# The last convolution batch in eight half-width steps, idle products in a pause, and loads one store earlier

## The chip, the cores and the metric

One Trainium2 chip, eight cores. Each core takes one image of the batch of eight, and they share nothing but memory. The metric is device time in microseconds (us) of the slowest core. Engines: PE is TensorE, DVE is VectorE, ACT is ScalarE, POOL is GpSimd; SP (SyncE) issues nearly all DMAs.

## The reference

```python
# x: (8, 64, 256, 256) f32; w1: (256, 64), w2: (64, 256), cweight: (4, 3, 64, 2)
def _L0_conv_ref(x, w1, b1, w2, b2, cweight):
    h = einsum('bchw,oc->bohw', x, w1) + b1          # 64 -> 256 channels
    h = gelu(h, approximate=False)
    y = einsum('bchw,oc->bohw', h, w2) + b2          # 256 -> 64 channels
    # cut into 4x4 patches; rfft2, times a complex weight per channel, irfft2
    yf = rfft2(patches(y), norm='ortho') * (cweight[..., 0] + 1j * cweight[..., 1])
    return unpatch(irfft2(yf, s=(4, 4), norm='ortho'))
return x + _L0_conv_ref(group_norm(x, G=32), ...)
```

The filter on a 4x4 patch is a circular convolution with its own 16 taps for each channel. The kernel computes it as a small matrix product per channel; what is added last is x itself.

## The kernel before

A core holds its whole image in `image`: 128 partitions, 64 chunks (`CHUNKS`) of 512 columns (`CW`). First x is loaded and its statistics are taken by DVE. Then a main loop runs over 32 couples of two chunks (`COUPLES`). For each couple DVE centres the chunks, PE makes the hidden layer (`mm1`, L409) in PSUM, ACT applies Gelu (L246), PE makes y (`mm2`, L425), ACT copies it with its bias into `ysb` (L256, L260), and DVE transposes it back into `image` with channels and positions swapped (`transpose`, L338).

The convolution comes in 32 groups (`GROUPS`), each with 128 x 1024 results. A group needs the transposed chunks of its batch. Groups 0 to 23 (`IN_BURSTS` = 24) belong to chunks 0 to 47 and run in pairs inside the main loop. Groups 24 to 31 (`SMALLS`) are done by `convolve` (L466): 16 products of 128 columns, each two instructions in the profile. Groups 24 to 27 belong to chunks 48 to 55. Groups 28 to 31 (`FIRST_LAST` to `LAST`) belong to chunks 56 to 63, and can start only when the last chunk of the image is transposed. They are the last batch. Their four results stand in four different PSUM places:

```python
return (hps[:, 0], hps[:, 1], yps[:], zps[:])[n - FIRST_LAST] if n >= FIRST_LAST else zps[:]
```

`add_x` (L346, L349) on DVE adds the original x to a group's result in place, in the buffer where that x was loaded. For groups 24 to 31 that buffer is a part of `image` that is no longer needed. Then SP stores the group (L212; the last one in two halves, L224). A group is 512 KB of loads and 512 KB of stores.

SP's program is one queue written out by hand: for each group n it waits for the add (`z_added`), issues the store, for n of 1 to 20 waits for the store before it and loads the x of group n + 3 into the freed ring buffer, and then issues the loads (L199) that the table `BEHIND` puts behind store n. The table says behind which store the x of groups 24 to 31 is loaded:

```python
BEHIND = {24: 21, 25: 22, 26: 23, 27: 24, 28: 25, 29: 25, 30: 26, 31: 26}
```

PE's order at the end: the last `mm2`, `convolve(27)`, a wait for ACT's last copy of y (`ycopied`) and for the last transposition (`transposed`), then `convolve(28)` to `convolve(31)`. The last one reuses `zps` and so waits until group 27 is added. DVE's order at the end: the last two transpositions, then the adds of groups 27 to 31.

`idle` (L477) is an existing helper: products whose result nobody reads, issued while the statistics are taken.

Of the kernel before, what the change touches and what calls it, by code (L numbers as in the profile page):

```python
# [9 lines left out]
ALU = mybir.AluOpType  # L10
# [4 lines left out]
PATCH = 4  # L15
# [23 lines left out]
GROUPS = IN_BURSTS + len(SMALLS)  # L39
LAST = GROUPS - 1  # L40
FIRST_LAST = LAST + 1 - CL // PART
EVERY = CHUNKS // GROUPS
RING = 4
SUMS = 8
BURST_PAIRS = range(16, 28)
BEHIND = {24: 21, 25: 22, 26: 23, 27: 24, 28: 25, 29: 25, 30: 26, 31: 26}

STAT = 6
FREQS = PATCH * (PATCH // 2 + 1) * 2 * 2
# [5 lines left out]

PIECES = [4] * 15 + [2, 1, 1]
LOADS = [(sum(PIECES[:n]), chunks) for n, chunks in enumerate(PIECES)]
PACED = 24
IDLE = 2
IDLE_MEAN = 3  # L60
# [37 lines left out]
def program(nc, x, xo, smalls, out):  # L98
    ctx = ExitStack()
    with ctx:  # L100
# [67 lines left out]
        def channel(first, chunks, l, rows):  # L168
            return image[rows, first:first + chunks, l * BLK:(l + 1) * BLK]
# [7 lines left out]

        def z_of(n):

            if n < IN_BURSTS:  # L180
                return (yps, zps)[n % NI][:]
            return (hps[:, 0], hps[:, 1], yps[:], zps[:])[n - FIRST_LAST] if n >= FIRST_LAST else zps[:]

        def sum_of(n):

# [5 lines left out]
        @block.sync  # L191
        def _(sp):
            def load(piece):
                first, chunks = LOADS[piece]
                of = slice(first, first + chunks)
                sp.dma_start(image[:, of], x[:, of]).then_inc(x_in[piece % IN_FLIGHT], 16)  # L196

            def load_sums(n):
                sp.dma_start(sum_of(n), xo[:, n]).then_inc(xo_in[n % SUMS], 16)  # L199

            for piece in range(IN_FLIGHT):
                load(piece)
            for piece in range(IN_FLIGHT, len(LOADS)):

                sp.wait_ge(x_in[piece % IN_FLIGHT], 16 * (piece // IN_FLIGHT))
                load(piece)
            for n in range(RING):
                load_sums(n)
            for n in range(LAST):

                sp.wait_ge(z_added, n + 1)
                sp.dma_start(out[:, n], sum_of(n)).then_inc(x_out[n % SUMS], 16)  # L212
                if 1 <= n <= IN_BURSTS - RING:

                    sp.wait_ge(x_out[(n - 1) % SUMS], 16 * ((n - 1) // SUMS + 1))
                    load_sums(n - 1 + RING)
                for later, store in BEHIND.items():

                    if store == n:
                        load_sums(later)  # L220
            for ch in range(CH):

                sp.wait_ge(z_added, LAST + 1 + ch)
                sp.dma_start(out[:, LAST, ch], sum_of(LAST)[:, ch]).then_inc(x_out[LAST % SUMS], 16)  # L224
            for k in range(SUMS):

                sp.wait_ge(x_out[k], 16 * ((LAST + 1) // SUMS + (CH - 1 if k == LAST % SUMS else 0)))

        @block.gpsimd
        def _(pool):  # L230
# [64 lines left out]
        @block.vector  # L295
        def _(dve):
            V = nc.vector

            def gather(out, first, chunks):

                behind = HALF_CHUNK * (first + chunks)
                from_ = HALF_CHUNK * first - (1 if first else 0)
                dve.drain()  # L303
                done = V.bn_aggr(out, stats[:, from_:behind].rearrange("p u s -> p (u s)"))  # L304
                if first + chunks == CHUNKS:
                    done.then_inc(counted, 1)
                dve.drain()

            def condense(first, mark):

                gather(early[:], first, mark - first)
                triple = stats[:, HALF_CHUNK * mark - 1]
                V.memset(triple[:, 0:1], mark * CW)
                V.tensor_copy(triple[:, 1:2], early[:, 0:1])
                V.tensor_scalar(triple[:, 2:3], early[:, 1:2], mark * CW, None, ALU.mult)

            def moments():

                gather(members[:, 0, 1:], MARKS[-1], CHUNKS - MARKS[-1])
                V.tensor_copy(members[0:C, 1], members[C:P, 0])  # L320
                V.tensor_copy(members[C:P, 1], members[0:C, 0])
                dve.drain()
                V.stream_shuffle(members[:, NI:], members[:, 0:NI],
                                 [m ^ 1 for m in range(32)]).then_inc(counted, 1)
                dve.drain()
                V.bn_aggr(group[:], members[:].rearrange("p u s -> p (u s)"))
                dve.drain()
                V.tensor_scalar(var[:], group[:, 1:2], EPS, None, ALU.add).then_inc(var_ready, 1)
                V.tensor_scalar(nmean[:], group[:, 0:1], -1.0, None, ALU.mult).then_inc(nmean_ready, 1)

            def centre(j):
                for c in range(TWO * j, TWO * j + TWO):
                    V.tensor_scalar(image[:, c], image[:, c], nmean[:], None, ALU.add).then_inc(centred, 1)  # L333

            def transpose(j, a):

                dve.wait_ge(ycopied, TWO * j + a + 1)
                V.transpose(turned(TWO * j + a), ysb[:, j % 2, a]).then_inc(transposed, 1)  # L338

            def add_x(n):  # L340

                dve.wait_ge(z_ready, n // NI + 1 if n < IN_BURSTS else n + 1 - IN_BURSTS // NI)
                dve.wait_ge(xo_in[n % SUMS], 16 * (n // SUMS + 1))
                part = sum_of(n)
                if n < LAST:
                    V.tensor_tensor(part, z_of(n), part, ALU.add).then_inc(z_added, 1)  # L346
                else:
                    for i in range(NI):
                        V.tensor_tensor(part[:, i], z_of(n)[:, i], part[:, i], ALU.add).then_inc(z_added, 1)  # L349

            V.memset(nhalf[:], -0.5).then_inc(nhalf_ready, 1)
            V.memset(members[:, :, 0:1], 1.0)
            for piece, (first, chunks) in enumerate(LOADS):
                if first in MARKS:
                    condense(max((0, *(m for m in MARKS if m < first))), first)

                dve.wait_ge(x_in[piece % IN_FLIGHT], 16 * (piece // IN_FLIGHT + 1))
                for c in range(first, first + chunks):
                    done = V.bn_stats(stats[:, HALF_CHUNK * c:HALF_CHUNK * (c + 1)], image[:, c])  # L359
                    if c >= CHUNKS - PACED:  # L360
                        done.then_inc(counted, 1)
            moments()

            dve.wait_ge(nmean_ready, 1)
            centre(0)

            dve.wait_ge(rstd_ready, 1)
            V.tensor_scalar(w1scaled[:, 0:C], w1[:, 0:C], rstd[:], None, ALU.mult).then_inc(w1_scaled, 1)
            V.tensor_scalar(w1scaled[:, C:], w1[:, C:], rstd[:], None, ALU.mult).then_inc(w1_scaled, 1)
            for j in range(1, AHEAD):  # L370
                centre(j)
            for j in range(COUPLES):
                n = IN_BURSTS + j - BURST_PAIRS[-1] - 2
                if IN_BURSTS <= n:
                    add_x(n)
                if j + AHEAD < COUPLES:
                    centre(j + AHEAD)
                transpose(j, 0)
                if j in BURST_PAIRS:
                    k = BURST_PAIRS.index(j)  # L380
                    add_x(NI * k)
                    add_x(NI * k + 1)
                transpose(j, 1)
            for n in range(FIRST_LAST - 1, GROUPS):
                add_x(n)

        @block.tensor
        def _(pe):
# [62 lines left out]
            def convolve(n):  # L451

                first, cl = SMALLS[n - IN_BURSTS]

                pe.wait_ge(transposed, first + SMALL)
                if n < FIRST_LAST:

                    pe.wait_ge(z_added, n)
                if n == LAST:

                    pe.wait_ge(z_added, FIRST_LAST)
                for j in range(PART):
                    m, h = divmod(j, HALVES)
                    for i in range(NI):
                        rows = slice(i * C, (i + 1) * C)
                        last = T.matmul(z_of(n)[h * C:(h + 1) * C, i, m * N:(m + 1) * N], wconv[rows, cl + j],  # L466
                                        channel(first, SMALL, cl + j, rows), start=True, stop=True)
                last.then_inc(z_ready, 1)

            pe.wait_ge(small_in, 16)  # L470
# [42 lines left out]
            for u in range(SETS * BURST_PAIRS[-1] + 10, COUPLES * SETS + LAG):  # L513
# [3 lines left out]
                if (u - LAG) % SETS == SETS - 1:  # L517
                    n += 1
                    convolve(n)

            pe.wait_ge(ycopied, CHUNKS)
            for n in range(FIRST_LAST, GROUPS):
                convolve(n)


# [60 lines left out]
```

## Time and profile before

| | us |
|---|---|
| median of 3 runs | 318.34 (318.22 to 318.91) |
| the profiled execution, its own time | 316.93 |
| its span on the slowest core (core 7) | 315.2 |
| spans of the other cores | 313.3 to 314.8 |
| PE busy, core 7 | 265.8 (84%) |
| DVE busy, core 7 | 165.5 (53%) |
| ACT busy, core 7 | 174.6 (55%) |

The span runs from the first to the last instruction of a core; the execution's own time is 1.7 us longer. All times in the trace are counted from the start of the span. A granted clock of 1.00 is TensorE at 2.4 GHz, 0.50 is 1.2 GHz. The DMA share of a stretch is the mean busy share of the core's 16 DMA engines.

### The profile page before, as it was taken

What the parts mean: (1) busy time and instruction counts of PE and PEld (TensorE: products, weight loads), DVE (VectorE), ACT (ScalarE), POOL (GpSimd) and SP (SyncE); (2) the same over time, 40 slices, a digit from 0 to 9 for tenths busy, and PEclk for the clock granted to TensorE, in tenths of its full rate; (3) what the DMA queues carried; (4) which work ended last, traced back from release to release, by engine and by line L of the source; (5) the groups of instructions that cost most, each with busy time, mean ns of one, the idle gap of its engine ahead of it and who ended that gap; (6) DMA issues with size and microseconds to landing.
All of it is one profiled execution on the core that took longest, in us unless ns stands there. A gap on an engine that the chain in (4) does not pass through costs nothing.

```text
span 315.2 us, 6559 instructions; the slowest of 8 cores (313.3 to 315.2 us)
## 1 busy us (share of the span) xinstructions
PE 265.8 (84%) x2932; PEld 108.6 (34%) x2932; DVE 165.5 (53%) x249; ACT 174.6 (55%) x167; POOL 2.2 (1%) x6
## 2 busy tenths in 40 slices
PE   0200078999999999999999999999999999999971
PEld 0000077733333333333333333333333333344461
DVE  0687989903443333444333366666666655563353
ACT  1200000088787778877778866666666666556610
POOL 0100000100000000000000000000000000000000
PEclk9999999999999999999999999999999999999978
DMA  7999999700000000000000046788778787774686
GB/s 185 309 342 341 341 348 312 266 2 0 2 0 2 0 2 3 0 2 0 2 0 2 2 141 181 252 255 262 272 259 257 257 275 243 241 255 135 203 265 269
DMA packets 12124, 51.11 MB, mean 162 GB/s; under 512 B 1344, under 2 KB 1344, under 8 KB 10176
## 3 DMA queue, kind: packets, MB, share of 16 engines
q1 hardware_dynamic: 11952, 50.34, 49.0%
q8 instruction: 23, 0.38, 0.6%
q10 hardware_dynamic: 144, 0.36, 0.4%
q14 instruction: 5, 0.04, 0.0%
HBM read 33.91 MB, written 16.78 MB: 161 GB/s over the span
## 4 chain that ended last, share of the span: by engine, by line
PE 79%; DMA 13%; DVE 4%; issue 1%; DVEq 1%; SPq 0%; ACT 0%
PE hps L409 35%; PE yps L425 26%; DMA image<-x 13%; PE zps L425 9%; PE yps L446 4%; PE hps L477 2%; DVE stats L359 2%; PE hps L466 1%; PE zps L446 1%; PE zps L466 1%; DVE image L338 1%; DVE image L346 0%; SPq L196 0%; DVEq L303 0%; DVE early L304 0%
## 5 line engine op out<-in xcount | busy, mean ns | idle before, releaser
L246 ACT ACTIVATE hid<-hps,small 128x1024 f32<-128x1024 f32 x127 | 138.8, 1114 | 86.5 <-PE hps L409 86.4
L409 PE MATMUL hps<-image,w1scaled 64*64 64x512 f32 x1016 | 128.0, 592 | 0.0
L338 DVE STREAM_TRANSPOSE image<-ysb 128x512 f32<-128x512 f32 x64 | 64.1, 1049 | 117.8 <-ACT ysb L256 115.3
L425 PE MATMUL yps<-hid,small 64*64 64x512 f32 x768 | 92.8, 589 | 0.0
L409 PEld LDWEIGHTS hps<-image,w1scaled 64*64 64x64 f32 x1016 | 37.4, 133 | 69.8 <-issue 65.1
L425 PEld LDWEIGHTS yps<-hid,small 64*64 64x64 f32 x768 | 29.6, 133 | 52.8 <-issue 51.3
L359 DVE BATCH_NORM_STATS2 stats<-image 128x6 f32<-128x512 f32 x64 | 39.2, 679 | 14.6 <-DMA image<-x 14.6
L477 PE MATMUL hps<-wconv 128*128 128x128 f32 x114 | 18.6, 325 | 29.2 <-DVE stats L359 29.2
L256 ACT ACTIVATE ysb<-yps,small 128x1024 f32<-128x1024 f32 x23 | 25.6, 1111 | 26.7 <-issue 26.7
L425 PE MATMUL zps<-hid,small 64*64 64x512 f32 x256 | 33.2, 589 | 0.0
L477 PEld LDWEIGHTS hps<-wconv 128*128 128x128 f32 x114 | 16.8, 222 | 32.3 <-issue 29.6
L333 DVE TENSOR_SCALAR image<-image,nmean 128x512 f32<-128x512 f32 x64 | 25.9, 446 | 0.0
L346 DVE TENSOR_TENSOR sums<-yps,sums 128x1024 f32<-128x1024 f32 x12 | 14.7, 1225 | 8.4 <-PE zps L446 8.4
L425 PEld LDWEIGHTS zps<-hid,small 64*64 64x64 f32 x256 | 9.8, 133 | 17.7 <-issue 17.7
L446 PE MATMUL zps<-image,wconv 32*32 32x512 f32 (+1 forms) x256 | 15.1, 492 | 0.0
L446 PE MATMUL yps<-image,wconv 32*32 32x512 f32 (+1 forms) x256 | 14.9, 492 | 0.0
L346 DVE TENSOR_TENSOR sums<-zps,sums 128x1024 f32<-128x1024 f32 x12 | 14.6, 1214 | 0.0
L472 PE MATMUL zps<-scaled,small 96*128 96x512 f32 x2 | 2.0, 1128 | 11.6 <-POOL scaled L233 11.6
L256 ACT ACTIVATE ysb<-zps,small 128x1024 f32<-128x1024 f32 x8 | 8.9, 1108 | 0.1
L273 ACT ACTIVATE wconv<-zps,small 128x512 f32<-128x512 f32 x4 | 2.4, 690 | 11.0 <-PE zps L472 11.0
L446 PEld LDWEIGHTS yps<-image,wconv 32*32 32x32 f32 x256 | 4.8, 103 | 10.5 <-issue 9.7
L466 PEld LDWEIGHTS zps<-image,wconv 64*64 64x64 f32 x160 | 4.8, 133 | 2.2 <-issue 2.2
(39 smaller groups left out, 41.7 us busy)
## 6 DMA issues: line engine op xcount, KB each, us to landing
image<-x SPq DMA_DIRECT2D x15, 1024.0 KB, 12.3
sums<-xo SPq DMA_DIRECT2D x24, 512.0 KB, 5.7
out<-sums SPq DMA_DIRECT2D x24, 512.0 KB, 5.9
image<-xo SPq DMA_DIRECT2D x8, 512.0 KB, 6.9
out<-image SPq DMA_DIRECT2D x7, 512.0 KB, 4.2
image<-x SPq DMA_DIRECT2D x1, 512.0 KB, 11.1
image<-x SPq DMA_DIRECT2D x2, 256.0 KB, 7.8
out<-image SPq DMA_DIRECT2D x2, 256.0 KB, 3.8
```

What stands on the lines that cost most here:

```text
L246: nc.scalar.activation(hid[:, u % KEPT], h_of(u), ACT.Gelu, bias=b1[:, u % SETS:u % SETS + 1]).then_inc(gelu_done, 1)
L256: nc.scalar.activation(ysb[:, j % 2], y_of(j), ACT.Identity, bias=b2[:, 0:1]).then_inc(ycopied, TWO)
L273: last = nc.scalar.activation(places[:, n // 2, n % 2], taps, ACT.Copy, scale=sel[:, n:n + 1])
L333: V.tensor_scalar(image[:, c], image[:, c], nmean[:], None, ALU.add).then_inc(centred, 1)
L338: V.transpose(turned(TWO * j + a), ysb[:, j % 2, a]).then_inc(transposed, 1)
L346: V.tensor_tensor(part, z_of(n), part, ALU.add).then_inc(z_added, 1)
L359: done = V.bn_stats(stats[:, HALF_CHUNK * c:HALF_CHUNK * (c + 1)], image[:, c])
L409: last = T.matmul(h[there, i], w1scaled[own, s * C:(s + 1) * C], image[own, TWO * j + a], start=True, stop=True)
L425: last = T.matmul(y[own, h], w2[there, s], hid[there, u % KEPT, i], start=s == 0, stop=s == SETS - 1)
L446: last = T.matmul(z_of(NI * k + i)[q * SQ:(q + 1) * SQ, ch, m * n:(m + 1) * n], wconv[rows, l, ch * SQ:(ch + 1) * SQ], channel(first, chun ...
L466: last = T.matmul(z_of(n)[h * C:(h + 1) * C, i, m * N:(m + 1) * N], wconv[rows, cl + j], channel(first, SMALL, cl + j, rows), start=True, ...
L477: T.matmul(hps[:, 0, 0, 0:P], wconv[:, 0:2].rearrange("p l c -> p (l c)"), wconv[:, 2:4].rearrange("p l c -> p (l c)"), start=True, stop=True)
```

## The change

Each of the groups 28 to 31 is cut in two steps (`STEPPED` = 2), so the last batch has eight steps of 128 x 512 results. PE does half a group (8 products) and signals, DVE adds 512 columns, SP stores 256 KB. Four PSUM places (`STEP_BANKS`) are used in turn, so from the fourth step on PE waits for an add. In the pause of PE behind `convolve(27)` five idle products are put, behind a wait for the last Gelu. `BEHIND` puts each load one store earlier. The host code sorts the same numbers in another order; the bytes moved are the same.

```diff
+STEPPED = 2
+STEP_BANKS = 4
-BEHIND = {24: 21, 25: 22, 26: 23, 27: 24, 28: 25, 29: 25, 30: 26, 31: 26}
+BEHIND = {24: 20, 25: 21, 26: 22, 27: 23, 28: 24, 29: 24, 30: 25, 31: 25}
+IDLE_END = 5
...
+        def z_of_step(n, step):
+            k = (STEPPED * (n - FIRST_LAST) + step) % STEP_BANKS
+            return (hps[:, 0], hps[:, 1], yps[:], zps[:])[k][:, :, 0:CW // STEPPED]
...
-            for n in range(LAST):
+            for n in range(FIRST_LAST):
                 sp.wait_ge(z_added, n + 1)
                 sp.dma_start(out[:, n], sum_of(n)).then_inc(x_out[n % SUMS], 16)
...
-            for ch in range(CH):
-                sp.wait_ge(z_added, LAST + 1 + ch)
-                sp.dma_start(out[:, LAST, ch], sum_of(LAST)[:, ch]).then_inc(x_out[LAST % SUMS], 16)
+            for n in range(FIRST_LAST, GROUPS):
+                for step in range(STEPPED):
+                    sp.wait_ge(z_added, FIRST_LAST + STEPPED * (n - FIRST_LAST) + step + 1)
+                    sp.dma_start(out[:, n, step], sum_of(n)[:, step]).then_inc(x_out[n % SUMS], 16)
...
+            def add_x_stepped(n):
+                dve.wait_ge(xo_in[n % SUMS], 16 * (n // SUMS + 1))
+                for step in range(STEPPED):
+                    dve.wait_ge(z_ready, FIRST_LAST - IN_BURSTS // NI + STEPPED * (n - FIRST_LAST) + step + 1)
+                    part = sum_of(n)[:, step].rearrange("p (i w) -> p i w", i=NI)
+                    V.tensor_tensor(part, z_of_step(n, step), part, ALU.add).then_inc(z_added, 1)
...
-            for n in range(FIRST_LAST - 1, GROUPS):
-                add_x(n)
+            add_x(FIRST_LAST - 1)
+            for n in range(FIRST_LAST, GROUPS):
+                add_x_stepped(n)
...
+            def convolve_step(n, step):
+                first, cl = SMALLS[n - IN_BURSTS]
+                done = STEPPED * (n - FIRST_LAST) + step
+                if done == 0:
+                    pe.wait_ge(transposed, first + SMALL)
+                if done >= STEP_BANKS - 1:
+                    pe.wait_ge(z_added, FIRST_LAST + done - STEP_BANKS + 1)
+                for j in range(PART // STEPPED):
+                    m, h = divmod(j, HALVES)
+                    l = cl + step * PART // STEPPED + j
+                    for i in range(NI):
+                        rows = slice(i * C, (i + 1) * C)
+                        last = T.matmul(z_of_step(n, step)[h * C:(h + 1) * C, i, m * N:(m + 1) * N], wconv[rows, l],
+                                        channel(first, SMALL, l, rows), start=True, stop=True)
+                last.then_inc(z_ready, 1)
...
+            pe.wait_ge(gelu_done, COUPLES * SETS)
+            idle(IDLE_END)
             pe.wait_ge(ycopied, CHUNKS)
             for n in range(FIRST_LAST, GROUPS):
-                convolve(n)
+                for step in range(STEPPED):
+                    convolve_step(n, step)
```

## Rows read from the trace of the kernel before

**Rows 1.** Page, part 4, the chain that ended last: shares of the span.
```profile
PE 79%; DMA 13%; DVE 4%; issue 1%; DVEq 1%; SPq 0%; ACT 0%
```

**Rows 2.** Spans and mean granted clock of cores 5, 6 and 7.
```profile
core 5: 314.8 us, clock 0.996
core 6: 313.4 us, clock 0.992
core 7: 315.2 us, clock 0.992
```

**Rows 3.** Timeline of DVE, core 7's end: start, duration, instruction, count, [idle before].
```profile
301.03 1.90 DVE L338 STREAM_TRANSPOSE image<-ysb 128x512 f32<-128x512 f32 x2 [2.46 <-ACT ysb L260]
302.78 1.20 DVE L346 TENSOR_TENSOR image<-zps,image 128x1024 f32<-128x1024 f32 x1
305.08 1.22 DVE L346 TENSOR_TENSOR image<-hps,image 128x1024 f32<-128x1024 f32 x1 [1.10 <-PE hps L466]
...
309.05 1.28 DVE L349 TENSOR_TENSOR image<-zps,image 128x512 f32<-128x512 f32 x2
```

**Rows 4.** Timeline of PE, core 7: group 27, then groups 28 and 29.
```profile
300.05 1.05 PE L466 MATMUL zps<-image,wconv 64*64 64x128 f32 x32
303.07 3.64 PE L466 MATMUL hps<-image,wconv 64*64 64x128 f32 x64 [1.97 <-DVE image L338]
```

**Rows 5.** Timeline of DVE on core 5 (first row) and core 6 (other two).
```profile
303.15 1.19 DVE L346 TENSOR_TENSOR image<-zps,image 128x1024 f32<-128x1024 f32 x1
...
301.67 1.19 DVE L346 TENSOR_TENSOR image<-zps,image 128x1024 f32<-128x1024 f32 x1
...
306.52 1.28 DVE L349 TENSOR_TENSOR image<-zps,image 128x512 f32<-128x512 f32 x2
```

**Rows 6.** Windows, core 7: length, engines' busy us, clock, DMA share, GB/s.
```profile
302.00:304.90 2.90, 1.83 (x36) 1.86 (x40) 1.98 (x3) 0.00 (x0) 0.00 (x0) 0.70 0.97 242
304.90:313.40 8.50, 3.56 (x100) 3.32 (x92) 4.77 (x5) 0.00 (x0) 0.00 (x0) 0.90 0.87 344
```

**Rows 7.** Windows, core 6.
```profile
303.70:310.70 7.00, 1.98 (x75) 1.74 (x64) 4.10 (x5) 0.00 (x0) 0.00 (x0) 0.83 0.94 370
310.70:313.00 2.30, 0.00 (x0) 0.00 (x0) 0.00 (x0) 0.00 (x0) 0.00 (x0) 0.50 0.05 20
```

**Rows 8.** Windows, core 5.
```profile
305.20:313.00 7.80, 1.96 (x72) 1.71 (x64) 4.07 (x5) 0.00 (x0) 0.00 (x0) 0.97 0.96 379
313.00:315.00 2.00, 0.00 (x0) 0.00 (x0) 0.00 (x0) 0.00 (x0) 0.00 (x0) 0.50 0.05 20
```

**Rows 9.** Timeline of SP, core 7: loads issued behind stores 25 and 26.
```profile
291.23 1.26 SPq L199 DMA_DIRECT2D image<-xo  x2
...
298.99 1.25 SPq L199 DMA_DIRECT2D image<-xo  x2
```

**Rows 10.** DMA issues of core 7 from 298.9: count, KB each, us to landing.
```profile
image<-xo SPq DMA_DIRECT2D x2, 512.0 KB, 7.1
```

**Rows 11.** DMA queues of core 7, 306 to 309: packets, MB, share of 16 engines.
```profile
q8 instruction: 1, 0.02, 1.9%
```

**Rows 12.** Windows, core 7: the stretches that get the moved loads.
```profile
291.00:298.60 7.60, 7.60 (x100) 3.28 (x96) 3.00 (x3) 5.33 (x6) 0.00 (x0) 1.00 0.71 210
...
266.00:275.00 9.00, 9.00 (x136) 3.37 (x132) 5.58 (x8) 5.74 (x6) 0.00 (x0) 1.00 0.72 235
```

**Rows 13.** Timeline of PE, core 7, while x is loaded: five idle products.
```profile
48.52 1.67 PE L477 MATMUL hps<-wconv 128*128 128x128 f32 x10 [0.45 <-DVE stats L359]
```

**Rows 14.** Windows, core 5: whole groups being stored, then the two halves of group 31.
```profile
309.00:310.00 1.00, 0.00 (x0) 0.00 (x0) 0.27 (x1) 0.00 (x0) 0.00 (x0) 1.00 1.02 401
...
311.00:312.00 1.00, 0.00 (x0) 0.00 (x0) 0.00 (x0) 0.00 (x0) 0.00 (x0) 1.00 0.98 375
```

**Rows 15.** SP's last issues and the last store's landing, core 7.
```profile
309.75 1.29 SPq L224 DMA_DIRECT2D out<-image  x2
...
out<-image SPq DMA_DIRECT2D x1, 256.0 KB, 4.3
```

More of the change, by code:

```diff
@@ L178, in z_of @@
         def z_of(n):
-            if n < IN_BURSTS:
-                return (yps, zps)[n % NI][:]
-            return (hps[:, 0], hps[:, 1], yps[:], zps[:])[n - FIRST_LAST] if n >= FIRST_LAST else zps[:]
+            return (yps, zps)[n % NI][:] if n < IN_BURSTS else zps[:]
+        def z_of_step(n, step):
+            k = (STEPPED * (n - FIRST_LAST) + step) % STEP_BANKS
+            return (hps[:, 0], hps[:, 1], yps[:], zps[:])[k][:, :, 0:CW // STEPPED]
         def sum_of(n):
@@ L220, in _ @@
                         load_sums(later)
-            for ch in range(CH):
-                sp.wait_ge(z_added, LAST + 1 + ch)
-                sp.dma_start(out[:, LAST, ch], sum_of(LAST)[:, ch]).then_inc(x_out[LAST % SUMS], 16)
+            for n in range(FIRST_LAST, GROUPS):
+                for step in range(STEPPED):
+                    sp.wait_ge(z_added, FIRST_LAST + STEPPED * (n - FIRST_LAST) + step + 1)
+                    sp.dma_start(out[:, n, step], sum_of(n)[:, step]).then_inc(x_out[n % SUMS], 16)
             for k in range(SUMS):
-                sp.wait_ge(x_out[k], 16 * ((LAST + 1) // SUMS + (CH - 1 if k == LAST % SUMS else 0)))
+                stepped = sum(n % SUMS == k for n in range(FIRST_LAST, GROUPS))
+                sp.wait_ge(x_out[k], 16 * (GROUPS // SUMS + stepped * (STEPPED - 1)))
         @block.gpsimd
@@ L344, in add_x @@
                 part = sum_of(n)
[L345 to L349, printed above, removed]
+                V.tensor_tensor(part, z_of(n), part, ALU.add).then_inc(z_added, 1)
+            def add_x_stepped(n):
[4 more added lines that the diff above has]
+                    V.tensor_tensor(part, z_of_step(n, step), part, ALU.add).then_inc(z_added, 1)
             V.memset(nhalf[:], -0.5).then_inc(nhalf_ready, 1)
@@ L455, in convolve @@
                 pe.wait_ge(transposed, first + SMALL)
[L456 to L461, printed above, removed]
+                pe.wait_ge(z_added, n)
                 for j in range(PART):
@@ L560 @@
         part = crossed[:, :, cl:cl + PART, first:first + SMALL]
-        part = part.reshape(B, CH, PART // HALVES, HALVES, SMALL, PATCH, NI, BLK, 2, PATCH)
-        onto[:, :, n] = part.transpose(0, 3, 1, 5, 9, 8, 6, 2, 4, 7).reshape(B, P, NI, CW)
+        steps = STEPPED if n >= FIRST_LAST else 1
+        part = part.reshape(B, CH, steps, PART // HALVES // steps, HALVES, SMALL, PATCH, NI, BLK, 2, PATCH)
+        onto[:, :, n] = part.transpose(0, 4, 1, 6, 10, 9, 2, 7, 3, 5, 8).reshape(B, P, NI, CW)
     maps = [{"x": np.ascontiguousarray(placed[b]), "xo": np.ascontiguousarray(onto[b]), "smalls": smalls} for b in range(B)]
@@ L578 @@
     for n, (first, cl) in enumerate(SMALLS, IN_BURSTS):
-        part = sums[:, :, n].reshape(B, HALVES, CH, PATCH, PATCH, 2, NI, PART // HALVES, SMALL, BLK)
+        steps = STEPPED if n >= FIRST_LAST else 1
+        part = sums[:, :, n].reshape(B, HALVES, CH, PATCH, PATCH, 2, steps, NI, PART // HALVES // steps, SMALL, BLK)
         crossed[:, :, cl:cl + PART, first:first + SMALL] = part.transpose(
-            0, 2, 7, 1, 8, 3, 6, 9, 5, 4).reshape(B, CH, PART, SMALL, PATCH, NI, BLK, 2, PATCH)
+            0, 2, 6, 8, 1, 9, 3, 7, 10, 5, 4).reshape(B, CH, PART, SMALL, PATCH, NI, BLK, 2, PATCH)
     result = crossed.copy()
```

## The prediction

> **What bounds the kernel now.** I read the chain of waits first. It is 79% PE [rows 1]: a main loop whose work on PE this change leaves alone, so it can act on the end only. There the timeline of DVE gives the frame. On core 7 the last transposition ends at 301.03 + 1.90 = 302.93, the add of group 27 at 302.78 + 1.20 = 303.98, and the last half add at 309.05 + 1.28 = 310.33 [rows 3]. The span ends at 315.2 [rows 2]. The chain of waits stops at that add; the 4.9 us behind it hold stores only.
>
> So I take the end of group 27's add as a zero for each core, since nothing that is changed lies on the path to it, and ask how much time follows. Core 7: 315.2 - 303.98 = 11.2 us. Core 5: 314.8 - (303.15 + 1.19) = 10.5 us. Core 6: 313.4 - (301.67 + 1.19) = 10.5 us [rows 2, 3, 5].
>
> Then the windows say what fills it. On core 6 the last add ends at 306.52 + 1.28 = 307.80, 5.6 us ahead of the end [rows 2, 5]. Its DMA is at a share of 0.94 from 303.70 to 310.70 and moves 7.00 x 370 = 2.59 MB [rows 7]. Groups 27 to 31 are five stores of 128 x 1024 x 4 bytes = 0.524 MB, together 2.62 MB. So on core 6 the end is a queue of stores. After it a share of 0.05 remains for 2.30 us [rows 7], which is about one of 16 engines (1/16 = 0.06): one straggler. A candidate is the engine that fetches instructions: one such packet takes 1.9% of 16 engines over 3 us, 0.019 x 16 x 3 = 0.9 us, in the middle of core 7's stores [rows 11].
>
> Core 7 carries more. From 304.90, when its first store's data can flow, to 313.40 it moves 8.50 x 344 = 2.92 MB [rows 6]: 0.30 MB more than the stores. These are loads of x, issued behind store 26 at 298.99 and landed 7.1 us later [rows 9, 10]. Its DMA share is 0.87 there, so it idles 0.13 x 8.50 = 1.1 us, against 0.06 x 7.00 = 0.4 us on core 6 [rows 6, 7]. The reason is PE: behind a pause of 1.97 us its granted clock is 0.70 on average, and groups 28 and 29 take 3.64 us where group 27 took 1.05 [rows 4, 6]. Stores come late, the queue runs dry. Core 5 has 7.80 x 379 = 2.96 MB, 0.34 MB of it loads, at a share of 0.96 and a clock of 0.97 [rows 8].
>
> **The change part by part.**
>
> *Loads one store earlier.* The x of groups 30 and 31 moves from 298.99 to behind store 25 at about 291 [rows 9], that of 28 and 29 to behind store 24. The stretch 291.00 to 298.60 moves 210 GB/s at a share of 0.71, also with two loads and one store [rows 12], so they fit and are done before 299. The tail loses 0.30 MB on core 7 and 0.34 MB on core 5; at 401 GB/s [rows 14] that is 0.75 and 0.85 us. At the front of the table the load of 24 now comes ahead of store 21 on SP and 25 behind it; that is 0.5 MB more in 266 to 275, where the share is 0.72 [rows 12]. SP's issue of it, about 0.63 us for one of two [rows 9], delays store 21 by less than that. No load waits for store 21, and group 23's load is ahead of the new one in the queue. I cost it at nothing; should it delay an add in a pair, that add holds the next transposition.
>
> *Eight steps.* The work of PE is the same. DVE's two halves take 1.28 us against 1.22 for a whole add [rows 3], so eight halves need 4 x 1.28 = 5.1 us at most. They can begin right at the zero, because step 0 needs half of a group. On core 7 the last add then ends at 303.98 + 5.1 = 309.1 rather than 310.33. From the fourth step on PE waits for an add; what is queued behind is the next step, for which only DVE waits. At full clock a step takes 1.05 / 2 = 0.53 us of PE [rows 4] against 0.64 of DVE, so PE is not late. If the clock falls, a step takes 3.64 / 4 = 0.91 us and eight 7.3 us, as long as today's end at most. The finer and earlier adds take away the excess idling of core 7's DMA, 1.1 - 0.4 = 0.7 us, and nothing on core 5.
>
> *Half-size stores.* SP has eight issues where it had five; two of them take 1.29 us, and the queue is then already long [rows 15]. The price is the rate: 375 GB/s while the halves of group 31 flow against 401 for whole groups [rows 14]. Three more groups, 1.57 MB, cost 1.57/375 - 1.57/401 = 0.27 us. Bounds: nothing (the share was 0.98 against 1.02, which explains more than half of it) and twice that. I take 0.2.
>
> The Trainium skill, page "DMA: Bandwidth & Descriptors", section "Bandwidth", speaks against this part: its rule is to batch transfers to at least 1 MiB, and its section "Anatomy of one DMA" fits 2.0 us plus the bytes at 436 GB/s to each DMA of another queue type. By that fit eight half stores in series would take an estimated 8 x 2.6 = 20.8 us, and the sum would end far on the slow side. The trace disagrees: core 5 sustains a share of 1.02 with 512 KB stores and 0.98 with 256 KB ones [rows 14], so a fixed cost is hidden behind its neighbours.
>
> *Idle products.* Five cost 1.67 us on PE [rows 13]. They start when group 27 is done, 300.05 + 1.05 = 301.10, and end at 302.77, before the transposition at 302.93 and group 28 at 303.07 [rows 3, 4]. They write `hps`, whose last Gelu is over before group 27. So they delay nothing; their cover is 0.3 us, and without it they would cost what overruns, up to the 0.5 us that DVE spends in group 27's add anyway. If they keep the clock at 1.00, PE gains on core 7. But core 5 had 0.97 without them and still ended at 314.8, so their price and gain to the slowest core is nothing, once the stores bound.
>
> *Sum.* Core 7: 315.2 - 0.75 - 0.7 + 0.2 = 313.95. Core 5: 314.8 - 0.85 + 0.2 = 314.15, now the slowest. Against 315.2 that is 1.05 us. One thing can take some back: the straggler. It costs core 6, whose queue was full from its zero on, 0.05 x 2.30 x 16 = 1.8 us of one engine [rows 7], and core 5 0.05 x 2.00 x 16 = 1.6 us [rows 8]. A full tail on core 5 may bring it to core 6's, 0.2 us more, which I take; the bounds are nothing and 0.6, if the loads that shared the engines with it hid a part. That leaves a gain of 0.85 us. The profiled execution took 316.93 and would take 316.1; the median of the runs stands 1.4 us above it, so 318.34 becomes 317.5.
>
> **The rivals.**
>
> *The stores alone set the end: no measurable change.* Core 6 had no late loads, a full clock up to its adds and still needs 10.5 us from the zero [rows 2, 5, 7]. If 10.5 is the floor, core 5, already there, stays at 314.8, core 7 comes to 303.98 + 10.5 = 314.5, and the slowest core gains 0.4 us: 317.9 to 318.1. For it: core 5 and core 6 agree although core 5 had loads. Against it: core 5's 0.34 MB have to be paid for somewhere. It wins if the straggler takes its 0.6 us. This is also the case in which the idle products and steps do what they say to no effect.
>
> *More gain.* If the straggler goes because the fetch falls outside the stores, the end is the last add's: 309.1, plus 4.3 us for the last landing [rows 15], plus 0.5 behind it: 313.9 on core 7, and 304.34 + 5.1 + 4.3 + 0.5 = 314.2 on core 5; a landing without a queue could be 1 us less. About 316.6. Against it: PE's instructions are only some 20 more, so the fetch stays in the tail.
>
> *Slower.* Half-size stores do not keep the queue full: each has 128 rows of 2 KB, as many as a whole store's rows of 4 KB. It decides when the 2.10 MB of groups 28 to 31 take the gain of 1.05 and 0.64 us more than 2.10/0.401 = 5.2 us, so below 2.10/6.9 = 305 GB/s. Then 319.0 or more. Against it: 375 GB/s [rows 14].
>
> **How the numbers follow.** 0.2% (0.64 us) is about what a measurement of this kernel tells from no change: below 317.70 is faster, above 318.98 slower. Forecast 0.50, with its own range 316.9 to 317.7; stores alone 0.33 (318.0); more gain 0.08 (316.6); slower 0.09 (319.0). The range takes in the first three with their bounds: 316.6 to 318.5. Faster 0.57, same 0.34, slower 0.09.
>
> **What would show it.** In the trace after: no load of x in flight when group 27's add ends; granted clock 1.00 on all cores through the adds; eight adds of 0.6 us back to back; DMA share near 1 and about 380 GB/s from 0.9 us behind the zero; the distance from the zero to the end about 9.8 to 10.3 us on every core. The prediction is wrong if that distance stays at 10.5 on the slow cores, if a gap stands between the half stores, if the zero itself moves, or if the idle products run past the last transposition.

## The result, and the profile after

| | before | after |
|---|---|---|
| median of 7 runs, us | 318.38 (318.22 to 318.96) | 317.67 (317.18 to 318.39) |
| ratio, 95% interval | 1 | 0.9967 (0.9955 to 0.9978) |
| profiled execution, us | 316.93 | 317.24 |
| its span, slowest core, us | 315.2 (core 7) | 315.4 (core 4) |

The change is faster by 0.71 us in the medians and by 0.33%, 1.05 us, by the ratio; forecast was 0.84 us. At 317.67 it lies just under the 317.70 that the prediction called faster. Two later measurements, on other chips, gave ratios of 0.9968 (0.9954 to 0.9982) and 0.9967 (0.9957 to 0.9978). The two profiled executions do not show it in their spans, and the trace tells why. The main loop starts with the first product of the hidden layer; here on core 7 before and, second row, on core 4 after (timeline of PE: start, duration).

```profile
61.33 1.52 PE L409 MATMUL hps<-image,w1scaled 64*64 64x512 f32 x12
```

```profile
62.55 1.52 PE L423 MATMUL hps<-image,w1scaled 64*64 64x512 f32 x12
```

From this start to the end of group 27's add, the zero of the prediction, all eight cores take 242.65 to 242.67 us before and 242.67 to 242.69 after. So the loop is untouched, and what came later is its start, which hangs on the loading of x: the mean over the cores was 60.8 before, 61.8 after, and 61.2 and 62.5 in two later profiles of the same changed kernel. The last x of the image landed at 56.3 before and 57.4 after. The start differs between chips: profiles of other variants below, with the loading stage left alone, have it at 60.8 to 60.9 on one chip, at 61.0 on a second and at 62.6 on a third. The profiled execution of before is not one of the seven runs in the table, all of which are slower. What can be compared between executions is what follows the zero. I call it the tail: span minus zero, one number for each core.

Spans after, the slowest core and two more:

```profile
core 3: 315.3 us, clock 0.992
core 4: 315.4 us, clock 0.993
core 5: 313.8 us, clock 0.997
```

DVE at the end of core 4 (first four rows: transpositions, group 27's add, first two steps, last step), and group 27's add and the last step on core 5:

```profile
302.25 1.92 DVE L346 STREAM_TRANSPOSE image<-ysb 128x512 f32<-128x512 f32 x2 [2.48 <-ACT ysb L268]
304.04 1.19 DVE L353 TENSOR_TENSOR image<-zps,image 128x1024 f32<-128x1024 f32 x1
305.15 1.26 DVE L362 TENSOR_TENSOR image<-hps,image 128x512 f32<-128x512 f32 x2
...
309.33 0.67 DVE L362 TENSOR_TENSOR image<-zps,image 128x512 f32<-128x512 f32 x1
...
303.15 1.20 DVE L353 TENSOR_TENSOR image<-zps,image 128x1024 f32<-128x1024 f32 x1
...
308.45 0.68 DVE L362 TENSOR_TENSOR image<-zps,image 128x512 f32<-128x512 f32 x1
```

The tail is 315.4 - (304.04 + 1.19) = 10.1 us on core 4 and 313.8 - 304.35 = 9.5 on core 5. It was 11.2 and 10.5 on the cores 7 and 5 of before [rows 2, 3, 5]. Over the eight cores its mean falls from 10.60 (10.25 to 11.17) to 10.08 (9.47 to 10.70). The last add ends 4.8 us behind the zero on every core, where it was 4.9 to 6.35; no idle time is shown between the steps, so DVE is never kept waiting for PE. PE on core 4:

```profile
301.28 1.05 PE L476 MATMUL zps<-image,wconv 64*64 64x128 f32 x32
302.26 1.38 PE L506 MATMUL hps<-wconv 128*128 128x128 f32 x10
304.32 1.10 PE L495 MATMUL hps<-image,wconv 64*64 64x128 f32 x32 [0.67 <-DVE image L346]
```

The idle products fill the pause and end 0.67 us before the first step, which takes 1.10 us with the second, where groups 28 and 29 took 3.64 [rows 4]. The windows of core 4, the last column but two being the granted clock:

```profile
302.50:306.10 3.60, 2.93 (x75) 2.77 (x78) 3.60 (x5) 0.30 (x1) 0.00 (x0) 1.00 0.03 6
306.10:313.60 7.50, 2.23 (x72) 1.68 (x64) 3.90 (x7) 0.00 (x0) 0.00 (x0) 0.82 0.91 346
313.60:315.40 1.80, 0.00 (x0) 0.00 (x0) 0.00 (x0) 0.00 (x0) 0.00 (x0) 0.50 0.03 13
```

The clock is 1.00 through the pause and the steps on all eight cores. The late loads are gone: the DMA engines stand still (0.03) until the first store's data flows, where core 7 had 0.97 before [rows 6], and then carry 7.50 x 346 = 2.60 MB, the stores alone.

Three things are new. First, the share of 0.91 hides a hole. One microsecond of core 4, and the next:

```profile
308.00:309.00 1.00, 0.33 (x14) 0.09 (x4) 1.00 (x3) 0.00 (x0) 0.00 (x0) 1.00 0.43 158
309.00:310.00 1.00, 0.00 (x0) 0.00 (x0) 1.00 (x2) 0.00 (x0) 0.00 (x0) 1.00 1.03 387
```

In it the engines run dry, though four half groups have been added by 307.6. SP holds the stores back: its issue of the second half store starts at 306.4 and takes 1724 ns (duration in ns, min/median/max), where the issues of core 7 took 332 to 693 before. Cores 2, 3 and 6 have the same hole; the other four have none, and there that issue takes 1.0 to 1.3 us.

```profile
L231 SPq DMA_DIRECT2D out<-image x1: 1724/1724/1724, 306.4 to 306.4; - x1
```

Second, in the same stretch lies an instruction fetch (queue, packets, MB, share of 16 engines over 304 to 307):

```profile
q8 instruction: 1, 0.02, 3.8%
```

0.038 x 16 x 3 = 1.8 us on one engine, twice the 0.9 of core 7 before [rows 11]. On the four cores with the hole the fetch takes 1.6 to 1.8 us and the tail is 10.1 to 10.7; on the other four they are 1.0 to 1.3 and 9.5 to 10.0. Third, on core 3 an add inside the main loop, that of group 23, waits for its x:

```profile
276.68 1.22 DVE L353 TENSOR_TENSOR sums<-zps,sums 128x1024 f32<-128x1024 f32 x1 [1.36 <-DMA sums<-xo]
```

It did not before. It costs nothing here, as the constant 242.68 us show. In some executions cores of one die or of both run in a disturbed state, at a lower granted clock and for longer; such executions are left out of ratios and core spans, and in two profiles below cores 6 and 7, which were in it, are left out.

### The profile page after: what moved, and what is told of

It reads as the page before. It is cut to its first block, busy times and chain, and to the rows that moved or that the text cites. A ratio compares the mean times of both kernels' runs of the same rounds, so it can differ in the third digit from the quotient of the medians.

```text
span 315.3 us, 6584 instructions; the slowest of 8 cores (313.5 to 315.4 us)
## 1 busy us (share of the span) xinstructions
PE 265.6 (84%) x2942; PEld 108.0 (34%) x2942; DVE 165.6 (53%) x252; ACT 174.9 (55%) x167; POOL 2.1 (1%) x6
## 4 chain that ended last, share of the span: by engine, by line
PE 79%; DMA 13%; DVE 4%; issue 1%; DVEq 1%; SPq 0%; ACT 0%
PE hps L423 35%; PE yps L439 26%; DMA image<-x 13%; PE zps L439 9%; PE yps L460 4%; PE hps L506 2%; DVE stats L372 2%; PE zps L460 1%; DVE image L362 1%; PE zps L476 1%; DVE image L346 1%; SPq L202 0%; DVEq L311 0%; PE hps L495 0%; DVE early L312 0%
## 5 line engine op out<-in xcount | busy, mean ns | idle before, releaser
L506 PE MATMUL hps<-wconv 128*128 128x128 f32 x124 | 19.9, 320 | 30.4 <-DVE stats L372 30.4
L506 PEld LDWEIGHTS hps<-wconv 128*128 128x128 f32 x124 | 17.9, 218 | 33.7 <-issue 30.6
L501 PE MATMUL zps<-scaled,small 96*128 96x512 f32 x2 | 2.0, 1127 | 11.1 <-POOL scaled L241 11.1
L460 PEld LDWEIGHTS yps<-image,wconv 32*32 32x32 f32 x256 | 4.8, 103 | 10.5 <-issue 9.7
L281 ACT ACTIVATE wconv<-zps,small 128x512 f32<-128x512 f32 x4 | 2.4, 693 | 10.6 <-PE zps L501 10.6
L353 DVE TENSOR_TENSOR image<-zps,image 128x1024 f32<-128x1024 f32 x4 | 4.8, 1190 | 0.0
```

The costliest lines, as they stand in the source:

```text
L460: last = T.matmul(z_of(NI * k + i)[q * SQ:(q + 1) * SQ, ch, m * n:(m + 1) * n], wconv[rows, l, ch * SQ:(ch + 1) * SQ], channel(first, chun ...
L506: T.matmul(hps[:, 0, 0, 0:P], wconv[:, 0:2].rearrange("p l c -> p (l c)"), wconv[:, 2:4].rearrange("p l c -> p (l c)"), start=True, stop=True)
```

## The experiments

Theory A is the prediction's: the end is a queue of stores, and loads that still ran in it made it longer. Rivals are that the clock (B) or the finer steps (C) made the gain. The runs also test the straggler, the engine that finishes last. Means of the tail are over eight cores; for the runs with the loads alone and the steps alone over cores 0 to 5. Ratios are to the kernel before, measured beside it on the same chip; absolute times differ between chips by more than the effects. A tail is known for the one profiled execution of a kernel alone. The spans of the eight cores are known for every execution; their mean, which I call the mean core span, is compared with that of the kernel before on the same chip, and such a difference is good to about 0.1 us.

**One part alone.** On the kernel before:

```diff
# loads_only
-BEHIND = {24: 21, 25: 22, 26: 23, 27: 24, 28: 25, 29: 25, 30: 26, 31: 26}
+BEHIND = {24: 20, 25: 21, 26: 22, 27: 23, 28: 24, 29: 24, 30: 25, 31: 25}
# idle_only
+IDLE_END = 5
...
+            pe.wait_ge(gelu_done, COUPLES * SETS)
+            idle(IDLE_END)
             pe.wait_ge(ycopied, CHUNKS)
# steps_only: the change, without the two edits above
```

> The kernel before with the new table of loads alone. I call the time from the end of group 27's add to the end of the span the tail; over the eight cores its mean was 10.60 us before (10.25 to 11.17) and 10.08 after the change (9.47 to 10.70). Theory A (the end is a queue of stores, and late loads lengthened it): the tail falls on the cores that had loads in it, mean about 10.35, time about 0.3 us less. Rival B (the gain is the clock kept up by the idle products): mean stays 10.6, no change. Rival C (the gain is the finer steps): 10.6, no change.

Ratio 0.9987 (0.9971 to 1.0002); mean tail 10.21. The tail agrees with A and with neither rival. The time points the same way, but its interval, from three runs, just holds no change. The mean core span is 0.3 us shorter, as A expected of the time.

> The kernel before with the five idle products alone. Theory A: granted clock 1.00 through the adds on all cores, last add at 4.9 to 5.3 us behind the zero on all cores instead of up to 6.35, yet a mean tail of 10.4 to 10.6 and no measurable change of time. Rival B (clock): mean tail 10.1, time 0.7 us less.

Ratio 1.0014 (0.9992 to 1.0036), mean tail 10.74. The clock was 1.00 through the adds on all cores, and nothing came of it by itself: B falls as the cause of the gain. Core 5 shows what bounds instead, here its span and its last adds:

```profile
core 5: 315.8 us, clock 0.989
```

```profile
302.59 1.20 DVE L347 TENSOR_TENSOR image<-zps,image 128x1024 f32<-128x1024 f32 x1
...
306.57 1.23 DVE L347 TENSOR_TENSOR image<-yps,image 128x1024 f32<-128x1024 f32 x1 [0.16 <-DMA image<-xo]
307.97 1.29 DVE L350 TENSOR_TENSOR image<-zps,image 128x512 f32<-128x512 f32 x2 [0.18 <-DMA image<-xo]
```

Two of its adds wait for x that is loaded too late, and its tail is 315.8 - 303.79 = 12.0 us, the longest seen.

> The change without the new table of loads and without the idle products. Theory A: loads still share the DMA engines with the first stores; mean tail 10.4 to 10.5, time 0.1 to 0.2 us less, not measurable. Rival C (the finer steps make the gain): mean tail 10.1, time 0.7 us less.

Ratio 1.0018 (1.0000 to 1.0035), mean tail 10.50. C falls too: without the earlier loads the steps gain nothing in time. The mean core span is 0.3 us longer rather than shorter.

**One part undone.** The change without its steps:

```diff
# loads_idle: the kernel before, with
+BEHIND = {24: 20, 25: 21, 26: 22, 27: 23, 28: 24, 29: 24, 30: 25, 31: 25}
+IDLE_END = 5
...
+            pe.wait_ge(gelu_done, COUPLES * SETS)
+            idle(IDLE_END)
             pe.wait_ge(ycopied, CHUNKS)
# whole_stores: the change, with
-            for n in range(FIRST_LAST, GROUPS):
-                for step in range(STEPPED):
-                    sp.wait_ge(z_added, FIRST_LAST + STEPPED * (n - FIRST_LAST) + step + 1)
-                    sp.dma_start(out[:, n, step], sum_of(n)[:, step]).then_inc(x_out[n % SUMS], 16)
+            for n in range(FIRST_LAST, LAST):      # group LAST still in halves
+                sp.wait_ge(z_added, FIRST_LAST + STEPPED * (n + 1 - FIRST_LAST))
+                sp.dma_start(out[:, n], sum_of(n)).then_inc(x_out[n % SUMS], 16)
...
```

> The change without its steps: the new table of loads and the idle products, groups 28 to 31 whole. Theory A (the steps gain about 0.2 us of tail, a first store 0.6 us sooner): mean tail 10.2 to 10.4 us, last add at 4.94, time 0.1 to 0.2 us more than the change. Rival C (the steps carry the gain): tail 10.6, time as before.

Ratio 0.9964 (0.9951 to 0.9978), mean tail 9.86, against 0.9967 (0.9957 to 0.9978) and 10.23 for the change beside it. The tail was expected up to 0.3 us longer than the change's and is 0.4 shorter: the steps buy nothing that these runs can tell. The mean core spans agree, 0.8 us under the kernel before without the steps and with them.

> The kernel after the change, but groups 28 to 30 are stored whole, each behind its second step; only group 31 is stored in halves. Theory A: the rate of half-size stores costs up to 0.2 us and their earlier start gains at most 0.2; mean tail 9.9 to 10.2. If half-size stores cost what the prediction bounded (0.27 us or twice that), the mean tail is 9.6 to 9.8; if the earlier start is what matters, 10.3 or more.

Ratio 0.9965 (0.9953 to 0.9978), mean tail 10.30, beside 0.9968 and 10.19 for the change. In time half-size stores are neither a gain nor a loss. On core 6 SP's issues took 0.33 us each up to the last, 0.91, with the fetch where it was, and the DMA share shows no hole. The stores ran at 393 to 401 GB/s over 307 to 310, where the change's half stores ran at 381 to 387 on core 4 over 309 to 313: the price of half-size stores is there in the rate. Against it stands that each whole store starts later. The tail was expected at 9.9 to 10.2; 10.3 was named as the sign that the earlier start matters, and the mean core span, 0.2 us longer than the change's, points the same way.

> The kernel after the change once more, beside the three others of this call. Theory A: mean tail 10.0 to 10.2 us with the fetch at 0.6 to 0.9 us behind the zero, as in its first profile; time 0.1 to 0.3% under the kernel before. The start of the main loop (first product of the hidden layer), which was 61.8 us in its first profile and 60.8 in that of the kernel before, should fall back to about 61, since nothing ahead of it was changed; rival E (the change slows the front): it stays near 61.8.

Ratio 0.9968 (0.9954 to 0.9982), mean tail 10.19, fetch at 0.63 to 1.21 us. The start of the main loop did not fall back to 61: it was 62.5 us on this chip, 62.6 in the run with whole stores, and 62.7 and 63.1 in two runs described below. No profile of the kernel before exists on this chip, but another number settles rival E. The mean core span is 0.8 us shorter than that of the kernel before here, and 0.8 on the chip of the next run. The loop takes the same 242.7 us in both kernels and the tail got shorter by 0.4, so a front later by 1 us would have made the mean core span longer. E falls.

> The kernel after the change beside the three others of this call. Theory A: mean tail 10.1 us, time 0.997 of the kernel before.

Ratio 0.9967 (0.9957 to 0.9978), mean tail 10.23.

**The fetch.** PE's instructions come in packets of 16 KB. When the count of instructions ahead of a point grows, the fetch comes sooner there. The constant PACED says over how many chunks of the loading stage PE does idle products; four instructions are in each product and two products in each chunk.

```diff
-PACED = 24
+PACED = 36      # fetch_early, fetch_early_b;  38: fetch_earlier;  44: fetch_wrapped
# loads_fetch_early: the kernel before with the new BEHIND and PACED = 40
```

> The kernel after the change with 12 more chunks paced by idle products while x is loaded (PACED 36 for 24): 96 more instructions for TensorE in a stretch in which it waits, so its last 16 KB instruction fetch comes 96 instructions earlier, some 1.3 us, ahead of the first store of the tail. Theory A with the straggler (one DMA engine fetches instructions and finishes last): the fetch lies before the zero + 0.9 us, the tail falls to 9.0 to 9.4 us on every core and its spread shrinks; time about 0.7 us less than after the change (about 317.0). Rival D (the straggler has nothing to do with the fetch): tail 10.1 as after the change, same time.

Ratio 0.9969 (0.9947 to 0.9991), mean tail 9.30 (8.91 to 9.75). The tail falls as expected. The fetch started at -0.13 to 0.61 us from the zero, some 0.6 us earlier than after the change rather than 1.3, and took 0.90 to 1.47. The mean core span is 1.0 us under the kernel before. The change itself was not run on that chip, so the time was left open.

> The kernel of the run with PACED 36 again, now on the same chip as the change itself, which the first time it was not. Theory A with the fetch: mean tail 9.3 us, 0.8 us less than the change, and a time 0.5 to 0.8 us less than the change (ratio to before 0.994 to 0.996). Rival G (the tail gets shorter but the longer idle work delays the front by as much): ratio 0.997, as the change.

Ratio 0.9943 (0.9929 to 0.9957), median 316.03 against 316.69 of the change and 317.74 before, mean tail 9.22. This kernel beats both, though its interval and the change's just touch, so rival G does not take the whole gain. It takes a part: the tail is 1.0 us shorter than the change's, the mean core span only 0.4, and here the main loop starts at 61.7 us in the mean where it started at 61.2 in the change's profile. In all five profiles with a larger PACED it starts later than in those of the same chip with PACED 24: 61.4 against 60.8 to 60.9; 61.7 and, with PACED 38, 61.4 against 61.0 and 61.2; 62.7 and 63.1 against 62.5 and 62.6. Core 6 of this kernel: span, group 27's add, a stretch that starts 2.5 us behind the zero, the last one, and the fetch over 304 to 307:

```profile
core 6: 313.7 us, clock 0.998
...
303.30 1.20 DVE L353 TENSOR_TENSOR image<-zps,image 128x1024 f32<-128x1024 f32 x1
...
307.00:308.00 1.00, 0.60 (x17) 0.36 (x16) 1.00 (x3) 0.00 (x0) 0.00 (x0) 1.00 1.00 375
...
313.00:314.00 1.00, 0.00 (x0) 0.00 (x0) 0.00 (x0) 0.00 (x0) 0.00 (x0) 0.50 0.00 0
...
q8 instruction: 1, 0.02, 1.9%
```

The same core in the run of the change beside it, where its tail is the longest of the eight; the first stretch starts 3.0 us behind the zero, the fetch is over 303 to 306:

```profile
core 6: 315.1 us, clock 0.991
...
302.81 1.20 DVE L353 TENSOR_TENSOR image<-zps,image 128x1024 f32<-128x1024 f32 x1
...
307.00:308.00 1.00, 0.12 (x5) 0.00 (x0) 1.00 (x2) 0.00 (x0) 0.00 (x0) 1.00 0.64 242
...
313.00:314.00 1.00, 0.00 (x0) 0.00 (x0) 0.00 (x0) 0.00 (x0) 0.00 (x0) 0.50 0.07 27
...
q8 instruction: 1, 0.02, 3.5%
```

313.7 - 304.50 = 9.2 us against 315.1 - 304.01 = 11.1. The fetch takes 0.9 us of its engine instead of 0.035 x 16 x 3 = 1.7, and the hole (0.64) is gone. So is the straggler: from 313 the change runs on at a share of 0.07, about that of one engine (1/16 = 0.06), and this kernel at 0.00.

> The kernel after the change with PACED 44 for 24: 160 more TensorE instructions ahead of the main loop, 64 more than with PACED 36. Theory A with the fetch: a fetch comes every 256 instructions, so one lies about 1.3 us ahead of the zero, harmless, and the next one falls into the stores at about 3 us behind it; the tail goes back up from 9.3 to 10.0 to 10.5 us. Rival D (the gain of the run with PACED 36 came from the longer idle work at the front, whatever the fetch does): the tail stays at 9.3 or falls.

Ratio 0.9992 (0.9981 to 1.0003), mean tail 10.55. Fetches at 2.6 to 2.9 us ahead of the zero and at 3.4 to 4.1 behind it, as expected. More idle work at the front than with PACED 36, and the gain is lost: D falls. The mean core span, too, is that of the kernel before. For the tail the place of the fetch is what counts. The Trainium skill, page "Runtime: NRT & Kernel Launch", section "Instruction fetch mechanics", says that a sequencer refills its instruction memory in blocks of 16 KiB, 256 instructions, and that the cost is mostly hidden. The first agrees with this run: 160 instructions more at the front moved one fetch out of the stores and the next one in. That the cost is hidden holds in the main loop, whose 242.7 us are the same in all these runs wherever the fetches fall, and not among the last stores.

> PACED 38, 16 more TensorE instructions ahead of the main loop than with 36. Theory A with the fetch: it comes about 0.3 us sooner and is nearly over when the first store's data flows; mean tail 9.0 to 9.3 us, time the same as with PACED 36 or 0.2 us less. If the next fetch, 256 instructions behind, comes to lie before the end of the stores, the tail is over 10 again.

Mean tail 9.34, fetch at -0.01 to 0.66 us: no earlier than with 36. The ratio is 0.9967 (0.9952 to 0.9982), not 0.994: the tail is 0.9 us shorter than the change's and the time is the same. The mean core span is 0.2 us shorter, so most of what the tail gains is lost ahead of the zero. The profile shows 0.2 us of it, a start of the main loop at 61.4 for 61.2; where the rest goes no run settles.

> The kernel before with the new table of loads and PACED 40, without the steps and without the idle products at the end. Theory A: the fetch is ahead of the stores, so cores whose clock stays at 1.00 have a tail of 9.2 to 9.6 us; cores whose clock falls in the pause end their adds at 6.1 and their tail at 10.0 to 10.3, since there the last add and its landing bound. The slowest core gains nothing against the change as it is. Rival F (steps and idle products are worth nothing at all): 9.3 on all cores.

Ratio 0.9979 (0.9961 to 0.9998), mean tail 9.66. Cores 1, 2, 3, 6 and 7 lost the clock, and their last adds end 5.8 to 6.3 us behind the zero; cores 0, 4 and 5 kept it and have tails of 9.2 to 9.6. The tails of the five are 9.6 to 10.4, so three of them did better than was expected. F falls in the tail of two cores, 10.1 and 10.4: once the fetch is out of the way, there the adds are late enough to matter. In the mean core span the kernel does as well as the change, 0.8 us under the kernel before. Core 1's adds:

```profile
303.46 1.20 DVE L346 TENSOR_TENSOR image<-zps,image 128x1024 f32<-128x1024 f32 x1
305.70 1.23 DVE L346 TENSOR_TENSOR image<-hps,image 128x1024 f32<-128x1024 f32 x1 [1.04 <-PE hps L466]
...
309.68 1.28 DVE L349 TENSOR_TENSOR image<-zps,image 128x512 f32<-128x512 f32 x2
```

| kernel | fetch from the zero, us | mean tail, us | ratio to before | mean core span against before, us |
|---|---|---|---|---|
| before | 1.4 to 3.9 | 10.60 | 1 | 0 |
| the change, three profiles | 0.6 to 1.4 | 10.08, 10.19, 10.23 | 0.9967, 0.9968, 0.9967 | not known, -0.8, -0.8 |
| loads and idle products | 0.7 to 0.9 | 9.86 | 0.9964 | -0.8 |
| the change, PACED 36, two profiles | -0.1 to 0.6 | 9.30, 9.22 | 0.9969, 0.9943 | -1.0, -1.2 |
| the change, PACED 38 | 0.0 to 0.7 | 9.34 | 0.9967 | -1.0 |
| the change, PACED 44 | -2.9 to -2.6, 3.4 to 4.1 | 10.55 | 0.9992 | 0.0 |

## Why the prediction was right, point by point

**What bounds.** Right: the end is the stores. Neither a full clock nor earlier adds moved the time alone.

**Loads.** Right in kind, and the part that carries the gain: the four variants that have the new table and leave PACED alone (the change, loads and idle products, whole stores, loads alone) are at 0.9964 to 0.9987, the two without it at 1.0014 and 1.0018. In the tail the loads alone gave 10.60 - 10.21 = 0.4 us in the mean; 0.75 to 0.85 was for the cores that had loads in it, and those were the slowest. Core 0, which the prediction did not look at, bears it out: loads landed up to 3.9 us behind its zero, and its tail was 11.05 before with a clock of 1.00. Costing the move in the main loop at nothing was right in time, but "group 23's load is ahead of the new one in the queue" did not protect it: its add waits for x by up to 1.36 us on core 3. The loop has room for that.

**Steps.** Adds every 0.60 us and a last add at 4.8 us behind the zero are as predicted (5.1 at most). The term of 0.7 us for core 7's idling DMA failed as a gain of the steps: without them the time is the same, and core 7's tail is 9.4. With them a hole of half a microsecond stands on four of eight cores, where SP's second half store takes 1.6 to 1.7 us to issue while the fetch runs. There "DMA share near 1 from 0.9 us behind the zero" is wrong. The price of half-size stores, 0.2, is seen in the rate and in no time.

**Idle products.** Right for what they do and cost: 1.38 us, over 0.67 us before the first step, clock 1.00, no gain in time by themselves. Whether they add something beside the earlier loads stays open. For it: ratios of 0.9964 with them and 0.9987 without, and mean core spans 0.8 and 0.3 us under before, on different chips. Against it: with the loads alone, of cores 0 to 5 the three that lost the clock have shorter tails (9.9 to 10.1) than the three that kept it (10.3 to 10.6); the fetch comes later on them, at 2.3 to 2.9 us.

**Straggler.** The mechanism was named as a candidate and the runs with other values of PACED bear it out: the place of the fetch moves the tail by 0.9 to 1.3 us. The trace does not name the engine that finishes last; that it is the one that fetched is inferred. Its size was off. The prediction let it take back 0.2 us; with the loads gone and the clock full, the fetch falls on the first stores, takes 0.9 to 1.8 us, and leaves a tail of 10.1 where 9.2 is possible. So the sum came out near the mark partly by luck. It took core 5 as the slowest, with 0.85 us off for the loads and 0.2 each on for half-size stores and straggler; without the 0.7 us core 7 would have stood at 314.65 and been the slowest. In the profile core 5's tail fell by 1.0 and is the shortest; the four longest tails are on the cores where the fetch takes 1.6 us or more, and they are within 0.2 us of the same cores' tails before. "More gain" was ruled out because the fetch would stay in the tail, which it did until it was moved on purpose. What moving it is worth in time is less sure than in the tail: 0.9943 in one run, but 0.9969 and 0.9967 in two others.

**Its signs of being wrong.** Two of the four came up in part. The distance from the zero stays at 10.4 to 10.7 us on cores 2, 3 and 6, where 9.8 to 10.3 was forecast for every core, and a gap stands between the half stores on four cores. The zero moved only with the start of the main loop, and the idle products did not run past the last transposition.

## What to carry to other kernels

Split a span at a point that the change cannot reach and compare what follows it on every core; here the front differed by 1 us between the two profiles, more than the effect. Then check a gain in the tail against many executions, since what comes ahead of the point can take it back. When stores end a kernel, clear loads out of the last stretch first; a faster engine ahead of a full queue buys nothing. Then look whether the last stretch runs at the share of one DMA engine, and what other transfers, an instruction fetch for one, fell among the stores.

## What the runs showed of the hardware

An instruction fetch of 16 KB is one packet on one of a core's 16 DMA engines: it took 0.9 us while the other engines stood still (ahead of the stores with PACED 44) and up to 1.8 us when it met stores. Behind the stores the DMA share then stays near that of one engine (1/16 = 0.06), 0.03 on core 4 over the last 1.8 us and 0.07 on core 6 of a later profile over 1 us; that the last landing waits for the engine that fetched is inferred from this share and from the runs with the fetch moved. A fetch at 0.6 to 1.4 us behind the zero gave mean tails of 9.9 to 10.3 where no load of x was late and PE kept its clock; one that starts about 0.7 us sooner gave 9.2 to 9.3. SP's issue of the next half store stretched from 0.3 to as much as 1.7 us in the same stretch, and did not on core 6 with whole stores; that both have one cause is argued from their times and was not tried apart.
